# Turning b1 earlier in a cross-attention and feed-forward kernel, and VectorE's statistics of the second x with it

## The edit

The transpose of b1 moves from behind the second projection to behind the first one, and writes `ps_e[3]` instead of `ps_t[2]`. The first batch's scores of tile 3, which go to that bank, wait for VectorE's copy; the turned probabilities no longer do. On VectorE `b1_columns()` moves from behind the first batch's reciprocals to behind `moments(0)`, so that `moments(1)` follows the reciprocals.

```diff
--- before.py
+++ after.py
@@ -543,8 +543,6 @@
                         pe.wait_ge(bank_read[j], N_PROBS1)
                     elif j < 2:
                         pe.wait_ge(qkT_done, 3 + j + 1)
-                    elif j == 2:
-                        pe.wait_ge(b1_col_done, 1)
                     for t in range(NT):
                         mm = nc.tensor.transpose(ps_t[j][:, t * P:(t + 1) * P], probs[:, t, j * P:(j + 1) * P], ident[:])
                     mm.then_inc(probsT_ready, 1)
@@ -641,14 +639,16 @@
                                              W_columns[:, s, k], ident[:])
             mm.then_inc(WT_ready, 1)
             first_projection()
+            pe.wait_ge(b1_here, 16)
+            nc.tensor.transpose(ps_e[3][:, 0:NF], b1_rows[:], ident[0:NF, 0:NF]).then_inc(b1T_ready, 1)
 
             def free(t):
                 if t == 1:
                     pe.wait_ge(qkT_done, 3)
+                if t == 3:
+                    pe.wait_ge(b1_col_done, 1)
             scores(0, range(NT), free)
             project(1, lambda k: None)
-            pe.wait_ge(b1_here, 16)
-            nc.tensor.transpose(ps_t[2][:, 0:NF], b1_rows[:], ident[0:NF, 0:NF]).then_inc(b1T_ready, 1)
             turn_xn(0)
             turn_probs(0)
             scores(1, range(NT), lambda t: pe.wait_ge(xn0_read, t + 1))
@@ -975,7 +975,7 @@
 
             def b1_columns():
                 dve.wait_ge(b1T_ready, 1)
-                nc.vector.tensor_copy(b1_col[:], ps_t[2][:, 0:NF]).then_inc(b1_col_done, 1)
+                nc.vector.tensor_copy(b1_col[:], ps_e[3][:, 0:NF]).then_inc(b1_col_done, 1)
                 nc.vector.memset(ones[:], 1.0).then_inc(ones_done, 1)
                 dve.wait_ge(b1_col_done, 1)
                 nc.vector.tensor_scalar(b1_abs[:].bitcast(I32), b1_col[:].bitcast(I32), 0x7FFFFFFF, None,
@@ -1029,6 +1029,7 @@
             nc.vector.memset(minus_half[:], -0.5).then_inc(minus_half_done, 1)
             copy_turned_ctx0()
             moments(0)
+            b1_columns()
             turn_ctx(1)
             maximum(0, 0)
             maximum(0, 1)
@@ -1037,7 +1038,6 @@
             maximum(0, 3)
             for t in range(1, NT):
                 inverse(0, t)
-            b1_columns()
             moments(1)
             low_turned_xn(0)
             low_turned_probs(0)
```

## What the kernel has to compute

```python
def reference(x, ctx, Wq, bq, Wk, bk, w1, b1, w2, b2):
    q, k = ctx @ Wq.T + bq, ctx @ Wk.T + bk
    attention = softmax(q @ k.T)
    x = x + layernorm(x) @ attention.T
    w1q, w2q = quant(w1), quant(w2)   # clip(round(w / mean|w|), -1, 1)
    h = gelu(layernorm(x) @ w1q.T + b1)
    return x + h @ w2q.T + b2
```

## Baseline

| what | value |
|---|---|
| time, median of 3 runs | 311.2 us (310.5 to 311.49) |
| profiled execution, its time and its span | 311.5 us, 309.7 us |
| TensorE busy | 304.0 us (98%) |
| VectorE busy | 159.1 us (51%) |
| ScalarE busy | 143.5 us (46%) |
| GpSimd busy | 120.9 us (39%) |
| granted TensorE clock | full in all 40 slices |
| ScalarE, high halves of the first turned x (L752) | 20.29 us, for 2.05 us |
| GpSimd, first probabilities normalised (L402) | 16.59 us, for 2.70 us |

### Profiler output for the unedited kernel

One profiled execution on the slowest core, in us unless ns is written; L12 is line 12 of the kernel. 1 busy time (PEld: TensorE's weight loads), 2 busy tenths in 40 slices (PEclk: granted clock), 3 DMA queues, 4 the chain that ended last, 5 costly groups with the idle time before them and its releaser, 6 DMA issues.

```text
span 309.7 us, 3709 instructions
## 1 busy us (share of the span) xinstructions
PE 304.0 (98%) x1413; PEld 146.6 (47%) x1413; DVE 159.1 (51%) x300; ACT 143.5 (46%) x254; POOL 120.9 (39%) x116
## 2 busy tenths in 40 slices
PE   8899999999999999999999999999999999999996
PEld 4364544444444444444544544444444444444455
DVE  0769797665599863845339342445433003442101
ACT  2287999586733506452654604544440017762000
POOL 0446349999978997000566620000640000000000
PEclk9999999999999999999999999999999999999999
DMA  6899999765553893000043954000035100000011
GB/s 203 235 372 410 349 256 210 141 121 116 104 103 62 166 213 135 2 0 0 0 49 67 185 102 145 0 0 2 0 68 125 49 34 0 2 0 0 34 49 55
DMA packets 65138, 32.24 MB, mean 104 GB/s; under 512 B 57424, under 2 KB 58464, under 8 KB 64608
## 3 DMA queue, kind: packets, MB, share of 16 engines
q1 hardware_dynamic: 64512, 31.73, 40.4%
q10 hardware_dynamic: 608, 0.27, 0.4%
HBM read 15.21 MB, written 4.19 MB: 63 GB/s over the span
## 4 chain that ended last, share of the span: by engine, by line
PE 97%; DVE 2%; issue 0%; ACT 0%; DVEq 0%
PE ps_t L595 36%; PE ps_e L620 25%; PE ps_e L576 13%; PE ps_e L609 9%; PE ps_e L525 4%; PE ps_e L627 2%; PE ps_t L494 2%; PE ps_e L634 1%; PE ps_e L517 1%; PE ps_e L507 1%; DVE stats L936 1%; PE ps_t L483 1%; PE ps_t L536 1%; PE ps_t L549 1%; PE ps_t L486 1%; PE ps_t L477 0%
## 5 line engine op out<-in xcount | busy, mean ns | idle before, releaser
L595 PE MATMUL ps_t<-x2T,w1T 128*128 128x512 f16 x512 | 112.1, 379 | 0.0
L797 ACT ACTIVATE ps_t<-ps_t,b_col 128x512 f32<-128x512 f32 x64 | 42.4, 664 | 96.0 <-PE ps_t L595 96.0
L595 PEld LDWEIGHTS ps_t<-x2T,w1T 128*128 128x128 f16 x512 | 50.1, 98 | 60.8 <-issue 0.6
L1018 DVE SCALAR_TENSOR_TENSOR gT_lo<-ps_t,h_scale,gT_hi 128x512 f16<-128x512 f32 x64 | 45.1, 746 | 63.3 <-ACT gT_hi L802 63.3
L620 PE MATMUL ps_e<-w_raw,gT_hi 128*128 128x512 f16 x176 | 66.7, 379 | 0.0
L620 PE MATMUL ps_e<-w_raw,gT_lo 128*128 128x512 f16 x176 | 66.7, 379 | 0.0
L372 POOL TENSOR_TENSOR rstd<-var_eps,minus_half 128x4 f32<-128x4 f32 (+1 forms) x9 | 9.0, 1001 | 90.9 <-DVE neg_mean L931 90.9
L802 ACT ACTIVATE gT_hi<-ps_t,h_scale 128x512 f16<-128x512 f32 x64 | 40.3, 684 | 0.0
L1024 DVE SCALAR_TENSOR_TENSOR x_sb<-ps_e,h_unscale,x_sb 128x512 f32<-128x512 f32 x15 | 11.0, 749 | 53.2 <-PE ps_e L620 50.5
L620 PEld LDWEIGHTS ps_e<-w_raw,gT_hi 128*128 128x128 f16 x176 | 17.2, 98 | 21.2 <-issue 0.8
L620 PEld LDWEIGHTS ps_e<-w_raw,gT_lo 128*128 128x128 f16 x176 | 17.3, 98 | 20.4
(11 more groups left out here) (105 smaller groups left out, 311.6 us busy)
## 6 DMA issues: line engine op xcount, KB each, us to landing
w_raw<-in_L_ffn_w SPq DMA_DIRECT2D x8, 1024.0 KB, 14.6
x_sb<-in_x SPq DMA_DIRECT2D x4, 1024.0 KB, 7.0
out<-x_sb SPq DMA_DIRECT2D x15, 256.0 KB, 3.0
ctx_sb<-in_ctx SPq DMA_DIRECT2D x12, 128.0 KB, 3.1
ctx_sb<-in_ctx SPq DMA_DIRECT2D x2, 256.0 KB, 4.1
b_sb<-in_L_ffn_b SPq DMA_DIRECT2D x1, 256.0 KB, 7.1
w_raw<-w_raw SPq DMA_TRANSPOSE x16, 3.8
out<-x_sb SPq DMA_DIRECT2D x2, 128.0 KB, 1.7
```

Source lines behind the costliest of these rows:

```text
L595: mm = nc.tensor.matmul(ps_t[t][:], w1T[:, k, j], x2T[:, b % 2, v, :, j], start=(v == 0 and j == 0), stop=(v == 1 and j == ND - 1))
L797: nc.scalar.activation(ps_t[t][:], ps_t[t][:], ACT.Gelu, scale=1.0 / LN_SCALE, bias=b1_col[:, k:k + 1]).then_inc(gelu_done, 1)
L1018: nc.vector.scalar_tensor_tensor(out=gT_lo[:, k], in0=ps_t[t][:], scalar=h_scale[:, 0:1], in1=gT_hi[:, k], op0=ALU.mult, op1=ALU.subtract) ...
```

## A guess before measuring

TensorE's own order of work was taken to bound the kernel; 0.73 us idle plus about 0.17 us for b1's turn, and up to 0.15 us overlap, took some 1.0 us off 311.2: 310.2 us, range 309.8 to 310.9.

## Timing with the edit

The edit hardly moved the run time (-0.43%).

| kernel | median | lowest to highest | runs |
|---|---|---|---|
| before | 310.93 us | 310.48 to 311.52 | 9 |
| changed | 309.61 us | 308.95 to 310.88 | 9 |

The ratio is 0.9957, with a 95% interval of 0.9945 to 0.9969: faster by 0.43%, 1.3 us. The profiled execution of the changed kernel took 310.88 us (span 309.1 us) and is the longest of the nine, so its rows may show more waiting than most executions had. The granted clock was full.

A forecast was written before the change was run, and what follows sets the result against it.

The forecast's parts named there:

- what is saved early reaches the end: On TensorE, whose order of work bounds the kernel: savings before its last wait reach the end nearly whole, if no producer lags.
- VectorE's 1.45 us of idle: After VectorE's last reciprocal: second x's statistics start at about 18.26 us, so the second scores lose their 0.73 us wait.
- up to 0.15: On TensorE: a start overlapping the end of the transposes before it adds up to 0.15 us.
- b1's turn hides in TensorE's wait for ScalarE: Before the first scores: b1's turn falls into TensorE's 0.46 us wait for the projection's copy, saving about 0.16 to 0.17 us.
- after 19 us TensorE waited only once: Ahead of the second batch's scores: TensorE's only wait after 19 us is for VectorE's low half of the turned first x.
- b1's column work fits into VectorE's idle time: Before the turn of the second ctx: VectorE's 1.31 us idle holds b1's column work of roughly 0.5 us.
- the prediction's way to the other side: Late second x, or early b1 turn delaying first scores or second ctx's turn: no earlier second scores, about 311.6 us.
- The range's lower end, 309.8: Whole kernel: fastest time in the predicted range of 309.8 to 310.9 us, around 310.2 us.

## Afterwards

### Why the gain came, and why it was larger than predicted

The main cause: VectorE no longer waits for TensorE to turn b1 before it takes the second x's statistics, and TensorE had been held by what follows from them. With VectorE's order alone changed and b1's turn left where it was on TensorE, the kernel took 309.78 us against 311.02 us; with b1 turned early but VectorE's statistics held to their old place, 310.77 us; with both, 309.58 us.

The table compares the profiled execution before with one of the changed kernel in which the first x landed near 9 us (309.32 us); starts are those of TensorE's instructions, and the stretches take out that the two began 0.61 us apart. (The first projection stands ahead of all that was changed; it started at 8.24 us in this profile of the kernel before and at 7.45 to 7.76 us in the five others.)

| stretch on TensorE | before | changed | gain |
|---|---|---|---|
| first projection to first scores | 8.24 to 12.37 | 7.63 to 11.76 | 0 |
| first scores to second projection | 12.37 to 15.91 | 11.76 to 15.30 | 0 |
| second projection to turn of the first x (held b1's turn) | 15.91 to 19.60 | 15.30 to 18.73 | 0.26 |
| turn of the first x | 19.60 to 21.40 | 18.73 to 20.48 | 0.05 |
| turn of probs to second scores (held the wait) | 21.40 to 24.04 | 20.48 to 22.23 | 0.89 |
| second scores to turn of the second x | 24.04 to 27.59 | 22.23 to 25.66 | 0.12 |
| turn of the second x to attention product | 27.59 to 29.54 | 25.66 to 27.41 | 0.20 |
| sum | 21.30 us | 19.78 us | 1.52 |

Point by point:

- That what is saved early reaches the end was right: from the start of the first attention product to the end of the span all six profiles (the kernel before, the changed one twice, three variants of it) took 280.1 to 280.2 us.
- That VectorE's 1.45 us of idle would go and the second scores start with no wait was right. 0.89 us fell away there: the shown wait of 0.73 us, and 0.16 us in which the next matmul can start inside the modelled end of the one before. The prediction had 0.73 plus up to 0.15.
- That b1's turn hides in TensorE's wait for ScalarE was right: the wait fell from 0.46 to 0.29 us, and the first scores start 4.13 us after the first projection in both kernels. What it leaves behind was mis-sized: 0.26 us, not 0.16 to 0.17. The latter was its start to the next start; its own start had also come 3.53 us behind the projection's, where now the transposes follow after 3.43. The turn of the first x behind it became 0.05 us shorter as well. By the medians b1's turn alone, with VectorE held, gave 0.25 us, with an interval from 0 to 0.81 us.
- That after 19 us TensorE waited only once was wrong, and this is the step that failed: the sum, 0.73 + 0.17 us and up to 0.15 us more, about 1.0 us, ended with the second scores, and the rows add up to 1.52 us. Of the 0.47 us that it lacks, 0.32 us are two later stands and 0.14 us the turn of b1.
- The two stands that it left out came after the second scores in the kernel before: 0.12 us until GpSimd had normalised the second x (done at 27.54, taken up at 27.59), and 0.20 us for ScalarE's first exponential of the second scores. In the kernel before and in four of the five other profiles, the first weight load of the turn starts 0.05 to 0.06 us behind GpSimd's end, and the attention product as close behind ScalarE's (27.54 to 27.59 us and 29.48 to 29.54 us before the change); in the fifth, of the whole change with an early x, the two producers are done 0.58 and 0.79 us ahead. Both stands follow from VectorE's statistics and low halves, so moving those up paid three times: 0.89, 0.12 and 0.20 us, together 1.21 us, where VectorE's order alone gave 1.24 us by the medians. The list of matmul waits does not show them, as the modelled end of the scores before (24.04 + 3.67 = 27.71) lies beyond the late start; the weight loads' waits name both, for 0.71 and 0.22 us. Delaying those two followers by hand, with no wait before the scores, stretched scores to attention product from 5.18 to 6.20 us, and the kernel took 310.21 us, with 311.08 us for the kernel before beside it. The hold was longer than the old delay, so this shows that they can bind without a stop at the scores; that they did bind before the change, and for how long, is read from the rows.
- The Trainium skill, "Perfetto Trace Analysis", section "Summary: the profiler window per engine type", says that the end of a TensorE slice is an estimate. The trace agrees: in the kernel before, the turn of the second x starts at 27.59 us, inside the slice of the scores that nominally ends at 27.71.
- That b1's column work fits into VectorE's idle time held only where the first x lands near 9 us. In the changed kernel's first profile it landed at 11.41, and TensorE waited 0.45 us for the turn of the second ctx, behind 0.49 us of b1's columns. From the first projection to the attention product that execution took 21.47 us, longer than the 21.30 us before. So the prediction's way to the other side, that the early turn of b1 holds up the first scores and the turn of the second ctx, does occur when the first x is late; it did not decide the median.
- The range's lower end, 309.8, missed 309.61. Part of that is the start: the forecast went out from 311.2, the median of three runs, where nine runs of the kernel before have 310.93 and 23 have 311.02. About 1.0 us less than those would be 309.9 to 310.0 us, still above 309.61; the rest is the sum that was too small.

How much of the difference between the medians' 1.3 to 1.4 us and the trace's 1.52 us comes from late landings of x stays open; the intervals (0.96 to 1.71 us for the nine runs, from 310.93 us) hold both.

### What to carry to other kernels

When a wait on the bounding engine is removed, follow what its late producer releases later on: each follower may carry a small wait of its own, and the gain is their sum. Read the waits of the weight loads beside those of the matmuls, since a short stand hides under a modelled end. Compare start to start over a stretch with the same work, and before a small instruction is moved out of a waiting engine's path, see whether its new place stays idle in executions with a late load, too: here it did not.

### What the runs showed of the hardware

The load of the first x was issued at 1.74 us in both the kernel before and the changed one, yet VectorE could start on it at 9.07 us in the one profile and at 11.41 us in the other; over six profiles of kernels with the same loads ahead of it the start lay at 8.90 to 9.10 us four times, and at 11.41 and 12.54 us in the others. Those two executions, at 310.88 and 311.95 us, were the longest of their kernels.

The first weight load of the attention product ran ahead of its matmul where nothing held it: it came at 27.30 us for a matmul at 27.41 in the early-x profile of the changed kernel, and at 29.54 for one at 29.54 in the kernel before, where it waited for ScalarE. The Trainium skill, "TensorE: Matmul & The Clock Gate", section "Step-by-step: what each phase is for", says that TensorE pulls weight loads ahead of matmuls in flight when certain conditions hold; the first row agrees, as the slice of the turn before it runs from 25.66 to 27.57 us.
